# Attention: value projections placed between the first group's maxima, in other banks

### What does this kernel compute?

```python
qkv = x @ w_qkv.T                                  # x: 640 tokens x 256, layer-normed
q, k, v = qkv split into 16 heads of 16
scores = q @ k.T * 16 ** -0.5 + bias[head]         # bias by relative position
attn = softmax(scores, axis=-1)
out = (attn @ v) merged @ w_proj.T + b_proj
```

### What does the change do?

The five value projections leave their place ahead of the events. Each now follows every second of the first ten maxima products of group 0, and they write the fourth PSUM pair. TensorE's waits for the splits go down to the waits that the slots and this pair need. ScalarE takes the first part of the near bias before it copies the values, and the first sum with the values waits for all five copies.

```diff
         def v_bank(i):
-            return pair[0][:, i % 2 * 512:i % 2 * 512 + E]
+            return pair[3][:, i % 2 * 512:i % 2 * 512 + E]
...
         def _(pe):
             mix["pe"](pe)
-            pe.wait_ge(ones_set, 1)
-            for i in range(NT):
+
+            def value_projection(i):
                 if i == 0:
-                    pe.wait_ge(parts_done, 1)
+                    pe.wait_ge(ones_set, 1)
+                    pe.wait_ge(mid_in, 4)
                 if i >= 2:
                     pe.wait_ge(v_out, i - 1)
                 for k in range(KC):
                     last = pe.matmul(v_bank(i), prep["y_rev"][:, k, i * P:(i + 1) * P], wqkv[:, k, 2 * E:3 * E],
                                      start=k == 0, stop=k == KC - 1)
                 last.then_inc(v_full, 1)
-            pe.wait_ge(parts_done, 4)
-            pe.wait_ge(v_out, NT)
+
             pe.wait_ge(prep["neg_ident_in"], 16)
             for e in events:
                 kind, g, i = e
                 s = g % SLOTS
                 if e in number:
+                    if number[e] < 3:
+                        pe.wait_ge(mid_in, number[e] + 1)
                     acquire(pe, e)
...
                     matmul_wide(pe, slot(e), stack[0:ROWS, s, 0, hh, qt * P:(qt + 1) * P],
                                 stack[0:ROWS, s, 1, hh, :], True, True).then_inc(full, 1)
+                    if g == 0 and i % 2 and i < 2 * NT:
+                        value_projection(i // 2)
...
                     if kind == "value":
                         pe.wait_ge(exp_done, g * units + (i + 1) * HG)
+                        if i == 0 and g == 0:
+                            pe.wait_ge(v_out, NT)
...
-            for i in range(NT):
-                act.wait_ge(v_full, i + 1)
-                act.activation(vaug[:, i, :, 0:DH], v_bank(i).rearrange("p (h r) -> p h r", h=H), ACT.Copy)\
-                   .then_inc(v_out, 1)
...
             near_part(0)
+            for i in range(NT):
+                act.wait_ge(v_full, i + 1)
+                act.activation(vaug[:, i, :, 0:DH], v_bank(i).rearrange("p (h r) -> p h r", h=H), ACT.Copy)\
+                   .then_inc(v_out, 1)
             act.wait_ge(prep["fc_in"], 16)
             take_abs(range(KC))
             near_part(1)
```

### What did one profiled run look like?

The page is one execution under the profiler, slowest core; times in us unless marked ns, Lnnn a source line. Parts: engine busy times, 40 slices in busy tenths (PEclk is TensorE's granted clock), DMA queues, the critical chain, the costliest instruction groups (busy, mean ns, idle before and its releaser), DMA issues. The chain is left out here.

```text
span 377.2 us, 4473 instructions; the slowest of 8 cores (365.9 to 377.2 us)
## 1 busy us (share of the span) xinstructions
PE 274.5 (73%) x1489; PEld 151.1 (40%) x1489; DVE 237.7 (63%) x530; ACT 167.9 (45%) x333; POOL 190.3 (50%) x147
## 2 busy tenths in 40 slices
PE   6898579888699986888699689999853351156373
PEld 1787441243223232332243355888530110046262
DVE  0853639878723697689545261468394999999510
ACT  1133543263255343745488333142558594594030
POOL 6650035009999999999300215150024587867120
PEclk9999865589756898999699899999996555559869
DMA  5796599100000558000300000000100000000000
GB/s 179 232 284 178 168 213 301 19 0 3 1 0 0 118 68 249 0 16 0 117 1 2 0 2 0 0 2 0 30 0 0 0 2 0 0 1 0 1 2 20
DMA packets 13855, 20.80 MB, mean 55 GB/s; under 512 B 6025, under 2 KB 10809, under 8 KB 13314
## 3 DMA queue, kind: packets, MB, share of 16 engines
q1 hardware_dynamic: 12850, 19.13, 19.1%
q10 hardware_dynamic: 976, 1.33, 1.3%
HBM read 18.01 MB, written 2.50 MB: 54 GB/s over the span
## 5 line engine op out<-in xcount | busy, mean ns | idle before, releaser
L1316 DVE CUSTOM_DVE_ANT_0 psum<-psum,bias_q 128x640 f32<-128x640 f32 x80 | 64.8, 843 | 26.4 <-PE psum L258 26.0
L1420 ACT ACTIVATE arena<-psum 128x640 f32<-128x640 f32 x60 | 41.1, 703 | 38.5 <-DVE psum L1333 33.8
L1333 DVE TENSOR_TENSOR psum<-psum,bias_q 128x384 f32<-128x384 f32 (+1 forms) x60 | 31.2, 527 | 25.7 <-PE psum L1260 25.5
L258 PE MATMUL psum<-arena 114*128 114x512 bf16 (+1 forms) x160 | 42.7, 367 | 5.8 <-DMA arena<-qk_dram 1.6
L1260 PE MATMUL psum<-arena 114*128 114x128 bf16 (+3 forms) x152 | 36.7, 315 | 13.0 <-ACT arena L1420 9.4
L1536 POOL TENSOR_TENSOR bias_k<-bias_q,arena 128x512 f32<-128x512 f32 x26 | 32.7, 1277 | 19.9 <-ACT bias_q L1722 15.6
L1602 PE MATMUL psum<-arena,picks 96*128 96x128 bf16 (+1 forms) x59 | 15.7, 383 | 36.3 <-ACT bias_q L1722 18.6
L1843 DVE TENSOR_TENSOR_SCAN late<-psum,bias_k 128x512 f32<-128x512 f32 x32 | 37.3, 1208 | 5.5 <-ACT psum L1716 3.8
L1716 ACT ACTIVATE psum<-arena,a_rep 128x512 f32<-128x512 f32 (+1 forms) x64 | 32.0, 529 | 16.8 <-DVE late L1843 13.2
L1279 PE MATMUL psum<-arena 128*32 128x512 f32 (+1 forms) x240 | 32.9, 495 | 0.9 <-ACT y_ft L1420 0.9
L240 POOL TENSOR_TENSOR arena<-arena 128x384 f32<-128x384 f32 (+2 forms) x24 | 15.0, 624 | 36.3 <-ACT arena L233 36.1
(11 more groups left out here) (189 smaller groups left out, 578.3 us busy)
## 6 DMA issues: line engine op xcount, KB each, us to landing
bias_q<-strip_dram SPq DMA_DIRECT2D x4, 768.0 KB, 7.7
arena<-qk_dram SPq DMA_DIRECT2D x16, 160.0 KB
arena<-in_x SPq DMA_DIRECT2D x4, 512.0 KB, 8.8
arena<-qk_dram SPq DMA_DIRECT2D x16, 80.0 KB
wfc<-in_wfc SPq DMA_DIRECT2D x1, 1024.0 KB, 17.4
wpj<-in_wpj SPq DMA_DIRECT2D x1, 1024.0 KB, 9.4
late<-in_wfc SPq DMA_DIRECT2D x1, 1024.0 KB, 7.1
late<-in_wpj SPq DMA_DIRECT2D x1, 1024.0 KB, 9.9
```

Source lines behind the costliest of these rows:

```text
L258: last = pe.matmul(out[:, a:min(a + 512, n)], lhsT, rhs[:, a:min(a + 512, n)], start=start, stop=stop)
L1316: dve.tensor_tensor_reduce(out=slot(e)[:, 0:L], in0=slot(e)[:, 0:L], in1=bias_q[:, w0:w0 + L], scale=1.0, scalar=LOWEST, op0=ALU.add, op1= ...
L1333: dve.tensor_tensor(ps, ps, near[:, g * HG + hh, x0:x0 + q1 - q0], ALU.add)\
L1420: act.activation(probs[n % NP][:, 0:tokens], slot(e)[:, 0:tokens], ACT.Exp).then_inc(exp_done, 1)
```

### How fast was the old version?

| | |
|---|---|
| time, median of 3 | 380.17 us (378.9 to 385.7) |
| profiled execution | 378.89 us, span of its slowest core (core 3) 377.2 us |
| spans of the odd cores 1, 3, 5, 7 | 373.2, 377.2, 371.7, 372.8 us |
| spans of the even cores 0, 2, 4, 6 | 368.7, 365.9, 366.6, 367.1 us |
| busy on core 3 | TensorE 73%, VectorE 63%, GpSimd 50%, ScalarE 45% |
| mean granted TensorE clock, core 3 | 0.821 |

### What was predicted before the run?

The stack's load was taken to bound the kernel ahead of the first maximum, VectorE's pace from there. 380.2 us plus 1.4 for VectorE's stall gave 381.6; the prediction was 381.5 us, range 379.2 to 384.5.

### Did it help?

The edit cost 0.66% of the run time.

The changed kernel took 381.79 us in the median of 20 executions, against 380.34 us for the kernel before in 20 executions beside it. The ratio is 1.0066, with a 95% interval of 1.0034 to 1.0099. By that ratio the change costs 2.5 us (1.3 to 3.8); the two medians differ by 1.45. The ratios in this document leave out executions in which one die was slowed at a lower clock, or which took over 1.5% longer than the fastest of their kernel: 17 of the 20 of the changed kernel are in.

The account below looks back on a forecast made before the run.

Parts of the forecast that it names:

- The front gains nothing: Ahead of the first maximum TensorE waits for group 0's stack load, which the change doesn't start earlier; no gain from moving projections.
- VectorE's pace and the price at full clock: Among the maxima: a VectorE pair takes 1.56 us; TensorE's pair with one projection takes 1.5 at full clock and just fits.
- Half clock behind the pause: Among the first maxima: a projection takes 1.7 us; one to two at half clock stall VectorE 1.2 to 2.4, less a little.
- The stall passes through "by as much": After the maxima: the split, the turning and the exponentials move back by as much as VectorE's stall, 1.2 to 2.4 us.
- The sum: Whole kernel: 380.2 us plus 1.4 is 381.6.
- The near bias: Ahead of the first exponential: the near bias's last part comes later, but before that exponential needs it; no size given.
- The strongest counter-case: Among the maxima: clock rises at once, three slots hide projections, earlier near part frees GpSimd and ScalarE; 379.8 us, no chance given.

### Why the prediction came out as it did

The main cause of the measured outcome, a ratio of 1.0066 (2.5 us, 1.3 to 3.8), is that the projections left a wait in which they cost nothing and went to a stretch in which VectorE cannot wait, at half of TensorE's clock. TensorE pauses about 12 us ahead of the first maximum, the granted clock is 0.50 (1.2 GHz) when it starts, the first projection takes 1.81 us, and VectorE stands still for 1.06 us, on one odd core for another 0.97. That the place costs the time is shown: with the projections put back into the wait, and all else as changed, there was no gap, the ratio was 0.9998 (0.9939 to 1.0057), and the odd cores' mean span was 373.4 us in the median, against 376.0 in the changed kernel and 374.3 before. With the projections computed twice in the new place the gaps came to 4.3 to 5.4 us on the odd cores, the ratio to 1.0229 (1.0078 to 1.0381) and that span to 380.2. That half clock makes the gap is shown in the traces; that the time returns at full clock is not, as the run that filled the pause scattered too much (median 381.85 us).

- **The front gains nothing: right, but it was put at no loss either.** The prediction said that the stack's load, not the projections, holds the first score product, so that taking them away there brings nothing. In the changed kernel the product still starts when the load lands, 7.33 us after the first issue of the load on core 3 (7.16 before), now behind 12.25 us without work on TensorE. With the projections back in front they took 6.24 us on core 1, and the load still came 0.90 us later than TensorE was ready. What the prediction left out is that the first score product itself runs at half clock behind the pause: the first maximum starts 0.88 us behind that product's start instead of 0.62, so 0.26 us are lost ahead of VectorE's stage on every core. With filler projections in the pause it was 0.62 again.

- **VectorE's pace and the price at full clock: right.** A pair of maxima takes VectorE 1.56 us; TensorE with a projection was put at 1.5, and the rows show 1.46 (57.64 to 59.10).

- **Half clock behind the pause: right, with the price of a projection 0.1 us low.** The projection was put at 1.7 us and took 1.81, and the stall for one was put at 1.2 us, less a little for the slots, and was 1.06. One to two of them were expected at half clock: most cores had one, core 5 two. With five filler projections in the pause the first projection took 0.92 us and seven of eight cores had no gap of VectorE; on the eighth the load came late, TensorE paused 3.31 us, and the projection again took 1.79 us. That is as the Trainium skill has it in "TensorE: Matmul & The Clock Gate", section "What's actually happening": the throttled state is the default, and activity releases it. The stretches agree: 0.50 behind the pause, 0.82 and then 1.00 while it works.

- **The stall passes through "by as much": only partly so.** The prediction moved the split, the turning and the exponentials back by the whole gap. The first split did move, from 15.8 to between 16.9 and 18.0 us behind the first maximum. But the second split stands at 41.2, 41.3 and 41.6 us on the three odd cores with one gap (40.8 to 41.2 before), and at 43.0 on the core with two. Part of one gap was given back there, and nearly all of both was kept. The first exponential moved from 23.6 us behind the first maximum to between 24.0 and 24.4 on the cores with one gap, and to 25.8 on the core with two.

- **The sum: right in sign, the size not settled.** The prediction's 1.4 us is inside the interval of 1.3 to 3.8, and its 381.5 us is 0.3 from the median. That closeness is partly luck: by the ratio the cost is 2.5 us, and by the medians of the odd cores' mean span it is 1.7. The delay of the first product, 0.26 us, was not in the sum; with it, the odd cores with one gap come to their first exponential 0.7 to 1.0 us later by these delays, and the core with two 2.4 us later. Another term that may be small is the number of projections at half clock. The time is that of the slowest of eight cores, and a core with two slow ones lost 2.2 us to its first split where the others lost 1.1 to 1.3. That the slowest core takes the worst case is an argument that no run tests. In the profiled execution of the changed kernel the core with two was not the slowest (374.4 us, against 376.6). It was the slowest when the near bias was moved (381.2 us, the other odd ones 371.8 to 375.3), but its first maximum also started late there, at 57.26 us against 53.64 on core 1. The two profiled executions can't settle the size: from first maximum to end the odd cores took 320.1 us in the mean before and 319.8 after, with up to 5.5 us between cores of one kernel, so the gap of about 1 us is lost in them. Nor do they settle whether the whole front comes later: over the profiled executions of all kernels the stack's load was first issued between 45.1 and 49.3 us on odd cores, with the projections ahead of the maxima as well (45.1 to 47.9).

- **The near bias: in time, but not harmless.** It was said that its last part comes later and before the first exponential needs it. It did: on core 0 it ended at 76.21 us and the first exponential started at 81.63. The prediction missed that the GpSimd operation ahead of that part then falls onto the first split of the four even cores, whose cast took 2.29 to 2.39 us instead of 0.18. It is no main cause of the time: with ScalarE's near-bias work moved ahead of the copies the cast was back at 0.18 us, and the kernel took 383.20 us, ratio 1.0092 (1.0035 to 1.0148). It costs the even cores, whose mean span rose from 367.9 to 373.0 us and came back to 370.4 with that move, but they end earlier than the odd ones.

- **The strongest counter-case** was a clock that rises at once and slots that hide the projections. That is what filler projections in the pause made of the stage: no gap of VectorE on seven cores, though the median of that kernel was 381.85 us. In the changed kernel nothing raises the clock ahead of the maxima.

### What carries over to other kernels?

Work that stands in the wait for a transfer, as these projections did, costs nothing there, and may hold TensorE's clock up for what follows; before moving it, price it at its new place at the clock that the engine will have there after the pause that its removal leaves. Follow also the engines that only change their order: an operation of GpSimd that lands on a short VectorE cast can cost more than the gap one was looking for. When the time is that of the slowest core, ask which cores each cost falls on.

### What did the runs show of the hardware?

A VectorE cast of 128x16 from f32 to bf16 was held until a GpSimd operation ended: 2.39 us instead of 0.18, from 72.35 to 74.74, beside a GpSimd f32 addition from 71.60 to 74.69. It was so on all four even cores (2.29 to 2.39 us), and gone on all four once the addition ran earlier. The maxima beside the same kind of GpSimd work kept their 0.86 us. This agrees with the Trainium skill, "SBUF — State Buffer", section "SBUF: two separate sides": VectorE and GpSimd share a pair of ports as an exclusive lock for a whole instruction, which VectorE needs in a two-port mode or with two inputs from SBUF; the maxima read one input from PSUM. In which mode the cast ran, no run here shows.

With filler projections in the wait, one core paused 3.31 us behind 6.10 us of them, and its next projection took 1.79 us from start to start (55.47 to 57.26); another paused 0.67 us, and its next took 0.92. The granted clock was 0.50 from 56 to 58 us on the first and 1.00 on the second. The first score product behind the pause of the first core still ran at full speed, with 0.62 us to the first maximum.
